# Sixteen copies of the routing gates in DRAM, read back in two half-chunk DMAs, in a fused 1x1 convolution and mixture-of-experts kernel on eight cores

## The chip, the cores and the metric

The kernel runs on one Trainium2 chip, on 8 cores. Each core works alone on 4 of the 32 images with one and the same program. The time is device microseconds of the slowest core. Before the change three runs gave a median of 390.64 us (387.47 to 391.90).

## The reference, cut to what matters

`x` is 32 x 256 x 80 x 80 in float32; a token is one pixel.

```
x_in   = silu(bn1(w1 @ x))                     # 256 -> 128 channels, per token
logits = router_w @ x_in + router_b            # 4 experts
wd     = softmax(logits), the best 2 kept and normalised to sum 1, the other 2 are 0
ye[e]  = silu(ebn[e](center[e] @ x_in))        # 128 -> 128, for e = 0..3 (centre tap of a 3x3 kernel)
mix    = sum over e of wd[e] * ye[e]           # wd[e] is one number per token
out    = silu(bn3(w3 @ mix)) + x               # 128 -> 256
```

The weight `wd[e]` of a token multiplies all 128 channels of `ye[e]`. Channels lie on the 128 partitions and tokens along the free dimension, so each row of 512 weights has to stand on every partition before VectorE can multiply. The change concerns the way by which these weights get there.

## The kernel before, in words

A core's 4 x 6400 tokens are cut into 50 chunks of 512. All engines run a fixed order: for each operation a table (`PE_ORDER`, `ACT_ORDER`, `DVE_ORDER`, `POOL_ORDER`, `SP_ORDER`) says by how many chunks it leads or lags, and `program_order` (L89) sorts by that. An engine then issues its operations strictly in this order, each after its semaphore waits. The router's work goes by pairs of chunks, so there are 25 pairs.

- **TensorE**, per chunk: `conv` (L702, 2 matmuls in float32, 7.88 chunks ahead), `router` (L718, L720), `expert0` to `expert3` (L687, L688, L690, three matmuls each) and `output0`, `output1` (L746).
- **ScalarE**: the silu of tokens (L481), of experts (L496) and of the output (L505).
- **GpSimd**: small steps of the routing, the last sum over experts (L436, `mix`) and the residual add (L441).
- **VectorE**: `turn_logits` (L570), ranks and gaps of the routing, `turn_gates` (L611: the finished weights of a pair of chunks are transposed in blocks of 32 into `weight_T`, 128 partitions x 32 floats), `spread_rows` (L638), and the products: `mul01` (L622, `acc<-ps_y,gates`, experts 0 and 1), `mul23` (L622, `ps_y<-ps_y,gates`, experts 2 and 3) and `add_pairs` (L649).

The gates travel like this. Partition p of `weight_T` holds 32 consecutive tokens of one expert's weights, 128 bytes. `gates_to_rows` (L321), once for a pair, writes these 128 rows to `gates_dram`, so that there each expert's 256 tokens of a half chunk are contiguous; there are two slots, used in turn. `gates_to_all` (L327 to L334), once for each chunk, reads them back: one DMA (L329) brings experts 2 and 3 to partitions 0, 32, 64 and 96 (16 KB), from where `spread_rows` copies them to the other partitions on VectorE, and one DMA (L332) brings experts 0 and 1 to all 128 partitions (512 KB: 128 partitions x 2 halves x 2 KB, all partitions from the same 4 KB). The second counts up `gates_in`, for which `mul01` waits (L631).

All of these DMAs, and all x loads (L313) and output stores (L345) of 512 KB a chunk, are issued by SyncE in one queue. For an even chunk n its order is: `gates_to_rows(n)`, `store(n-6)`, `load(n+11)`, the wait for `gates_out` (the write has landed, L327), `gates_to_all(n)`, `store(n-5)`, `load(n+12)`, `gates_to_all(n+1)`, and then the next pair.

On VectorE `turn_gates(n)` has lead 1.20, and `mul01` and `mul23` have -0.57 and -0.64. So `turn_gates` of one pair stands directly behind the products of the first chunk of the pair before it, and everything on VectorE behind a waiting `mul01` waits too. TensorE may reuse the banks of experts 0 and 1 for chunk n+1 only when `mul01(n)` is done (`low_products`, L731).

Of the kernel before, what the change touches and what calls it, by code (L numbers as in the profile page):

```python
# [21 lines left out]
P = 128  # L22
F32 = mybir.dt.float32
# [10 lines left out]
BLOCK = 32  # L34

QUARTERS = 4
HALF = CHUNK // 2
# [8 lines left out]
GATE_SLOTS = 4  # L46

SPREAD = 2
PAIR_SLOTS = 2


BANKS_UNTIL = 9
# [36 lines left out]
def program_order(leads, chunks, extra=()):  # L89

    timed = [(n - lead + FIRST.get((name, n), 0), i, name, n)
             for i, (name, lead) in enumerate(leads.items()) for n in chunks[name]]
    timed += [(at, -1, name, k) for at, name, k in extra]
    return [(name, n) for _, _, name, n in sorted(timed)]


def moe_conv_kernel(nc, x, params, w1, w_late, out):
# [9 lines left out]
    E = BLOCKS_LATE - CO  # L111
# [10 lines left out]
    with ctx:  # L122
        def sb(name, shape, dt=F32):
            return ctx.enter_context(nc.sbuf_tensor(name, shape, dt))

        def sem(name):
            return ctx.enter_context(nc.semaphore(name))
# [6 lines left out]
        gates = sb("gates", [P, GATE_SLOTS, 2, E, HALF])  # L134
# [36 lines left out]
        half = sb("half", G8)  # L171
# [6 lines left out]
        weight = sb("weight", [P, E, BLOCKS])  # L178
        weight_T = sb("weight_T", [P, PAIR_SLOTS, BLOCK])
        ident = sb("ident", [P, P])  # L180
# [11 lines left out]
        both_lo = router_both[:, :].rearrange("p (q c) -> p q c", q=QUARTERS)[:, :, E:2 * E]  # L192
        hi_alone = router_hi[:, :].rearrange("p (q c) -> p q c", q=QUARTERS)[:, :, 0:E]

        gates_dram = nc.dram_tensor("gates_dram", [PAIR_SLOTS, 2, 2, E, HALF], F32, kind="Internal").ap()


        params_in = sem("params_in")
# [40 lines left out]
        gates_in = [sem(f"gates_in{n}") for n in range(GATE_SLOTS)]  # L239
# [24 lines left out]
        def pair(n):  # L264
            return n // 2

        def parts_of(n):

            parts, at = [], 0
            while at < CHUNK:  # L270
                image, off = (n * CHUNK + at) // HW, (n * CHUNK + at) % HW
                wide = min(CHUNK - at, HW - off)
                parts.append((image, off, at, wide))
                at += wide
            return parts
# [5 lines left out]
        def stored(n):  # L281

            return 16 * sum(len(parts_of(m)) * (1 if m < n_pool_sums else CO)
                            for m in range(n % OUT_CHUNKS, n + 1, OUT_CHUNKS))
# [20 lines left out]
        @block.sync  # L305
        def _(sp):
            def load(n):

                if n >= X_CHUNKS:
                    sp.wait_ge(res_added, n - X_CHUNKS + 1)  # L310
                for image, off, at, wide in parts_of(n):
                    at += n % X_CHUNKS * CHUNK
                    sp.dma_start(x_ring[:, :, at:at + wide], x_v[image, :, :, off:off + wide])\  # L313
                        .then_inc(x_loaded[n % X_CHUNKS], 16)

            def gates_to_rows(n):
                slot = pair(n) % PAIR_SLOTS
                sp.wait_ge(gates_turned, pair(n) + 1)


                sp.dma_start(gates_dram[slot].rearrange("n h e (b c) -> (n h e b) c", c=BLOCK), weight_T[:, slot])\  # L321
                    .then_inc(gates_out, 16)

            def gates_to_all(n):

                if n % 2 == 0:
                    sp.wait_ge(gates_out, 16 * (pair(n) + 1))  # L327
                of_chunk = gates_dram[pair(n) % PAIR_SLOTS, n % 2].unsqueeze(0)
                sp.dma_start(gates[0:P:BLOCK, n % GATE_SLOTS, :, E - SPREAD:],  # L329
                             of_chunk[:, :, E - SPREAD:].to_broadcast([P // BLOCK, 2, SPREAD, HALF]))\  # L330
                    .then_inc(rows_in[n % GATE_SLOTS], 16)
                sp.dma_start(gates[:, n % GATE_SLOTS, :, 0:E - SPREAD],  # L332
                             of_chunk[:, :, 0:E - SPREAD].to_broadcast([P, 2, E - SPREAD, HALF]))\
                    .then_inc(gates_in[n % GATE_SLOTS], 16)  # L334

            def store(n):

                for js in ([slice(0, CO)] if n < n_pool_sums else [slice(j, j + 1) for j in range(CO)]):
                    if n < n_pool_sums:
                        sp.wait_ge(res_added, n + 1)  # L340
                    else:
                        sp.wait_ge(late_added[js.start], n - n_pool_sums + 1)
                    for image, off, at, wide in parts_of(n):
                        at += n % OUT_CHUNKS * CHUNK
                        sp.dma_start(out_v[image, :, js, off:off + wide], out_ring[:, js, at:at + wide])\  # L345
                            .then_inc(out_stored[n % OUT_CHUNKS], 16)

            sp.dma_start(par[:, :], params).then_inc(params_in, 16)
            ops = {"load": load, "gates_to_rows": gates_to_rows, "gates_to_all": gates_to_all, "store": store}
            for n in range(FIRST_LOADS):  # L350
                load(n)
            chunks = {"load": range(FIRST_LOADS, n_chunks), "gates_to_rows": pairs, "gates_to_all": every, "store": every}
            for name, n in program_order(SP_ORDER, chunks):
                ops[name](n)

            for n in range(n_chunks - OUT_CHUNKS, n_chunks):
                sp.wait_ge(out_stored[n % OUT_CHUNKS], stored(n))
# [159 lines left out]
        def _(dve):  # L517
# [90 lines left out]
            def turn_gates(n):  # L608

                dve.wait_ge(weight_made, pair(n) + 1)  # L610
                nc.vector.transpose(weight_T[:, pair(n) % PAIR_SLOTS], weight[:, :, :].rearrange("p e b -> p (e b)"))\  # L611
                    .then_inc(gates_turned, 1)
# [7 lines left out]
            def products(n, e, where):  # L620

                return nc.vector.tensor_tensor(  # L622
                    where.rearrange("p e (h c) -> p e h c", h=2),
                    ps_y[:, e:e + 2].rearrange("p e (h c) -> p e h c", h=2),
                    gates[:, n % GATE_SLOTS, :, e:e + 2].rearrange("p h e c -> p e h c"), ALU.mult)

            def mul01(n):

                if n >= 2:
                    dve.wait_ge(mix_made, n - 1)  # L630
                dve.wait_ge(gates_in[n % GATE_SLOTS], 16 * (n // GATE_SLOTS + 1))  # L631
                dve.wait_ge(y_made[0], n + 1)
                products(n, 0, acc[:, n % 2]).then_inc(low_products, 1)

# [10 lines left out]
            def add_pairs(n):  # L645
# [6 lines left out]
                   "ranks": ranks,  # L652
                   "flips": flips, "halves": halves, "gaps": gaps, "turn_gates": turn_gates, "low_tokens": low_tokens,
                   "mul01": mul01, "mul23": mul23, "add_pairs": add_pairs}
            chunks = dict.fromkeys(ops, pairs) | dict.fromkeys(("spread_rows", "low_tokens", "mul01", "mul23", "add_pairs"), every)
            for name, n in program_order(DVE_ORDER, chunks, [(LATE_LOW_AT[g], "low_late", g) for g in range(2)]):
# [113 lines left out]
def build_program(x_shape, params_shape, w1_shape, late_shape, out_shape):  # L770
    nc = bass.Bass("TRN2", target_bir_lowering=False)

    def given(name, shape):
        return nc.dram_tensor(name, shape, F32, kind="ExternalInput").ap()

    out = nc.dram_tensor("out", out_shape, F32, kind="ExternalOutput").ap()
    moe_conv_kernel(nc, given("x", x_shape), given("params", params_shape), given("w1", w1_shape),
                    given("w_late", late_shape), out)
    return nc
# [31 lines left out]
```

## Time and profile before

| | |
|---|---|
| median of three runs | 390.64 us (387.47 to 391.90) |
| the profiled execution, its own time | 390.16 us |
| span of its slowest core (core 4) | 388.6 us |
| spans of all eight cores | 371.1, 378.7, 373.9, 380.5, 388.6, 381.5, 386.5, 381.5 us |
| mean granted TensorE clock of core 4 | 0.977 |
| TensorE, VectorE, ScalarE, GpSimd busy on core 4 | 92%, 82%, 68%, 61% of the span |
| DMA | 80.8 MB, mean 208 GB/s |

The span runs from the first to the last instruction of the program on one core, and the time of an execution has 1.56 us beside the slowest span. The page and the views are those of core 4 unless another core is named. A share in the row of a DMA queue is the time that its packets took, as a share of the core's 16 DMA engines over the span. A DMA's time to landing starts at its issue and holds the time that it stands in the queue.

### The profile page before, as it was taken

To read this page: it belongs to the slowest core of one execution; us is meant where nothing else is said; L and a number is where in the kernel's file an instruction comes from. 1 tells how busy PE (TensorE), PEld (TensorE's weight loads), DVE (VectorE), ACT (ScalarE), POOL (GpSimd) and SP (SyncE) were. 2 spreads that over 40 slices of the span, in tenths; PEclk is the share of its full clock that TensorE was granted. 3 is DMA by queue.
4 is the path that set the end of the run, shared out by engine and by line. 5 is a ranking of instruction groups with operands and counts; after the bars stand their busy time and mean duration, and the time that the engine had idled before them with its cause. 6 is when DMAs were issued, how large, how long until landed. Compare 5 with 4: busy or idle time off the path is not lost.

```text
span 388.6 us, 5989 instructions; the slowest of 8 cores (371.1 to 388.6 us)
## 1 busy us (share of the span) xinstructions
PE 357.2 (92%) x1231; PEld 217.6 (56%) x1231; DVE 318.9 (82%) x496; ACT 263.5 (68%) x431; POOL 238.4 (61%) x310
## 2 busy tenths in 40 slices
PE   5999999999999999999899999989799999877792
PEld 4456566666656556566456665555366655444460
DVE  3258799999898789898689889878679899997783
ACT  1467677787877677777477868767477777666651
POOL 4333357678576575676566757747466677766743
PEclk9899999999999999999899999999899999999987
DMA  7974747799998977989788888998896667668854
GB/s 192 314 255 116 197 133 214 210 262 199 224 270 194 232 247 188 256 215 222 234 209 235 229 215 247 215 196 178 236 214 198 193 166 177 132 195 164 191 191 162
DMA packets 46587, 80.80 MB, mean 208 GB/s; under 512 B 6472, under 2 KB 8648, under 8 KB 46552
## 3 DMA queue, kind: packets, MB, share of 16 engines
q1 hardware_dynamic: 46264, 79.90, 78.1%
q10 hardware_dynamic: 288, 0.52, 0.5%
q14 instruction: 24, 0.20, 0.2%
q8 instruction: 11, 0.18, 0.2%
HBM read 53.79 MB, written 26.62 MB: 207 GB/s over the span
## 4 chain that ended last, share of the span: by engine, by line
PE 39%; DMA 35%; DVE 10%; issue 8%; ACT 4%; SPq 2%; DVEq 1%; POOL 0%; ACTq 0%; POOLq 0%
DMA gates<-gates_dram 22%; DMA gates_dram<-weight_T 11%; PE ps_tok L702 9%; PE ps_y L687 6%; PE ps_out L746 6%; PE ps_y L690 5%; PE ps_y L688 5%; PE ps_mix L746 4%; DVE ps_y L622 4%; DVE acc L622 3%; ACT ps_y L496 2%; DMA x_ring<-x 2%; PE ps_logits L718 2%; PE ps_logits L720 2%; SPq L329 1%
## 5 line engine op out<-in xcount | busy, mean ns | idle before, releaser
L496 ACT ACTIVATE ps_y<-ps_y,shift 128x512 f32<-128x512 f32 x200 | 132.1, 662 | 32.0 <-PE ps_y L690 28.3
L436 POOL TENSOR_TENSOR mix<-acc 128x512 f32<-128x512 f32 x50 | 64.9, 1297 | 104.1 <-DVE acc L649 104.1
L687 PE MATMUL ps_y<-tok_hi,wT_hi 128*128 128x512 f32 x200 | 105.9, 529 | 18.7 <-DVE acc L622 15.0
L441 POOL TENSOR_TENSOR out_ring<-out_ring,x_ring 128x1024 f32<-128x1024 f32 x48 | 114.1, 2376 | 0.1
L622 DVE TENSOR_TENSOR acc<-ps_y,gates 128x1024 f32<-128x1024 f32 x50 | 61.0, 1220 | 37.0 <-DMA gates<-gates_dram 36.9
L702 PE MATMUL ps_tok<-x_ring,w1T 128*128 128x512 f32 x176 | 84.5, 603 | 1.6 <-DMA x_ring<-x 1.0
L690 PE MATMUL ps_y<-tok_lo,wT_hi 128*128 128x512 f32 x200 | 79.7, 398 | 0.0
L688 PE MATMUL ps_y<-tok_hi,wT_lo 128*128 128x512 f32 x200 | 79.4, 397 | 0.0
L687 PEld LDWEIGHTS ps_y<-tok_hi,wT_hi 128*128 128x128 f32 x200 | 38.4, 192 | 67.8 <-issue 65.2
L638 DVE STREAM_SHUFFLE gates<-gates 128x1024 f32<-128x1024 f32 x50 | 67.3, 1347 | 0.0
L622 DVE TENSOR_TENSOR ps_y<-ps_y,gates 128x1024 f32<-128x1024 f32 x50 | 61.3, 1227 | 6.1 <-ACT ps_y L496 5.8
L649 DVE TENSOR_TENSOR acc<-ps_y,acc 128x1024 f32<-128x1024 f32 x50 | 60.6, 1212 | 0.5 <-issue 0.2
L481 ACT ACTIVATE ps_tok<-ps_tok,shift 128x512 f32<-128x512 f32 x44 | 29.1, 662 | 45.5 <-PE ps_tok L702 45.5
L702 PEld LDWEIGHTS ps_tok<-x_ring,w1T 128*128 128x128 f32 x176 | 33.4, 191 | 43.3 <-issue 41.5
L746 PE MATMUL ps_out<-mix,w3T 128*128 128x512 f32 x100 | 53.4, 617 | 1.1 <-POOL mix L436 1.1
L746 PE MATMUL ps_mix<-mix,w3T 128*128 128x512 f32 x100 | 51.2, 592 | 0.1
L688 PEld LDWEIGHTS ps_y<-tok_hi,wT_lo 128*128 128x128 f32 x200 | 38.4, 192 | 16.1 <-issue 12.1
L505 ACT ACTIVATE out_ring<-ps_out,shift 128x512 f32<-128x512 f32 x50 | 34.5, 690 | 17.5 <-PE ps_out L746 17.5
L690 PEld LDWEIGHTS ps_y<-tok_lo,wT_hi 128*128 128x128 f32 x200 | 38.0, 190 | 8.8
L505 ACT ACTIVATE out_ring<-ps_mix,shift 128x512 f32<-128x512 f32 x50 | 34.4, 688 | 9.7 <-PE ps_mix L746 9.5
L616 DVE TENSOR_TENSOR tok_lo<-ps_tok,tok_hi 128x512 fp32r<-128x512 f32 x44 | 29.8, 677 | 8.0 <-ACT tok_hi L487 8.0
L718 PE MATMUL ps_logits<-tok_hi,router_both 128*128 128x256 f32 x100 | 27.5, 297 | 0.6 <-DVE tok_lo L616 0.6
(75 smaller groups left out, 311.4 us busy)
## 6 DMA issues: line engine op xcount, KB each, us to landing
gates<-gates_dram SPq DMA_DIRECT2D x50, 512.0 KB, 8.1
x_ring<-x SPq DMA_DIRECT2D x48, 512.0 KB, 7.1
out<-out_ring SPq DMA_DIRECT2D x46, 512.0 KB, 5.9
out<-out_ring SPq DMA_DIRECT2D x8, 256.0 KB, 3.2
x_ring<-x SPq DMA_DIRECT2D x4, 256.0 KB, 8.7
gates<-gates_dram SPq DMA_DIRECT2D x50, 16.0 KB
gates_dram<-weight_T SPq DMA_DIRECT2D x25, 16.0 KB, 3.4
late_raw<-w_late ACTq DMA_DIRECT2D x1, 384.0 KB, 6.2
```

The lines of the kernel that those rows point to most:

```text
L436: nc.gpsimd.tensor_tensor(mix[:, n % 2], acc[:, n % 2, 0], acc[:, n % 2, 1], ALU.add)\
L441: nc.gpsimd.tensor_tensor(out_ring[:, :, out_place(n)], out_ring[:, :, out_place(n)], x_ring[:, :, x_place(n)], ALU.add).then_inc(res_adde ...
L496: silu = nc.scalar.activation(ps_y[:, e], ps_y[:, e], ACT.Silu, bias=shift[:, 1 + e:2 + e])
L505: nc.scalar.activation(out_ring[:, j, out_place(n)], output_bank(j)[:, :], ACT.Silu, bias=shift[:, 1 + E + j:2 + E + j]).then_inc(out_silu ...
L622: return nc.vector.tensor_tensor(where.rearrange("p e (h c) -> p e h c", h=2), ps_y[:, e:e + 2].rearrange("p e (h c) -> p e h c", h=2), ga ...
L638: nc.vector.stream_shuffle(rows, rows, [0] * BLOCK).then_inc(rows_spread, 1)
L649: nc.vector.tensor_tensor(acc[:, n % 2], ps_y[:, 2:4], acc[:, n % 2], ALU.add).then_inc(sums_made, 1)
L687: nc.tensor.matmul(where, wT_hi[:, m0 + k], hi[k], start=(k == 0), stop=False)
L688: nc.tensor.matmul(where, wT_lo[:, m0 + k], hi[k], start=False, stop=False)
L690: last = nc.tensor.matmul(where, wT_hi[:, m0 + k], lo[k], start=False, stop=(k == len(hi) - 1))
L702: last = nc.tensor.matmul(token_bank(n)[:, :], w1T[:, k], x_ring[:, k, x_place(n)], start=(k == 0), stop=(k == KC - 1))
L746: nc.tensor.matmul(output_bank(j)[:, :], w3T[:, j], mix[:, n % 2], start=True, stop=True)\
```

## The change

`gates_dram` gets a dimension of 16 copies. `gates_to_rows` writes each partition's 128 bytes 16 times, into every copy, in one DMA; the copies of a slot lie 16 KB apart. `gates_to_all` reads copy p // 8 for partition p, where all partitions read one copy before; its 512 KB go in two DMAs, one for each half chunk, each with rows of 2 KB. The small DMA of experts 2 and 3 takes copies 0 to 3 for its four partitions. `mul01` waits for both DMAs. Nothing else is touched.

```diff
+COPIES = 16
-        gates_dram = nc.dram_tensor("gates_dram", [PAIR_SLOTS, 2, 2, E, HALF], F32, kind="Internal").ap()
+        gates_dram = nc.dram_tensor("gates_dram", [PAIR_SLOTS, COPIES, 2, 2, E, HALF], F32, kind="Internal").ap()
...
-                sp.dma_start(gates_dram[slot].rearrange("n h e (b c) -> (n h e b) c", c=BLOCK), weight_T[:, slot])\
+                sp.dma_start(gates_dram[slot].rearrange("r n h e (b c) -> (n h e b) r c", c=BLOCK),
+                             weight_T[:, slot].unsqueeze(1).to_broadcast([P, COPIES, BLOCK]))\
                     .then_inc(gates_out, 16)
...
-                of_chunk = gates_dram[pair(n) % PAIR_SLOTS, n % 2].unsqueeze(0)
+                of_chunk = gates_dram[pair(n) % PAIR_SLOTS, :, n % 2]
                 sp.dma_start(gates[0:P:BLOCK, n % GATE_SLOTS, :, E - SPREAD:],
-                             of_chunk[:, :, E - SPREAD:].to_broadcast([P // BLOCK, 2, SPREAD, HALF]))\
+                             of_chunk[0:P // BLOCK, :, E - SPREAD:])\
                     .then_inc(rows_in[n % GATE_SLOTS], 16)
-                sp.dma_start(gates[:, n % GATE_SLOTS, :, 0:E - SPREAD],
-                             of_chunk[:, :, 0:E - SPREAD].to_broadcast([P, 2, E - SPREAD, HALF]))\
-                    .then_inc(gates_in[n % GATE_SLOTS], 16)
+                for half in range(2):
+                    sp.dma_start(gates[:, n % GATE_SLOTS, half, 0:E - SPREAD].rearrange("p e c -> p (e c)"),
+                                 of_chunk[:, half, 0:E - SPREAD].rearrange("r e c -> r (e c)").unsqueeze(1)
+                                 .to_broadcast([COPIES, P // COPIES, (E - SPREAD) * HALF]))\
+                        .then_inc(gates_in[n % GATE_SLOTS], 16)
...
-                dve.wait_ge(gates_in[n % GATE_SLOTS], 16 * (n // GATE_SLOTS + 1))
+                dve.wait_ge(gates_in[n % GATE_SLOTS], 32 * (n // GATE_SLOTS + 1))
```

## Rows read from the trace of the kernel before

**Rows 1.** The page: its head, and the busy time of TensorE and of the DMA engines.

```profile
span 388.6 us, 5989 instructions; the slowest of 8 cores (371.1 to 388.6 us)
...
PE 357.2 (92%) x1231; PEld 217.6 (56%) x1231; DVE 318.9 (82%) x496; ACT 263.5 (68%) x431; POOL 238.4 (61%) x310
...
DMA  7974747799998977989788888998896667668854
```

**Rows 2.** Spans and granted clock of three of the cores.

```profile
core 0: 371.1 us, clock 0.996
...
core 2: 373.9 us, clock 0.993
...
core 4: 388.6 us, clock 0.977
```

**Rows 3.** Waits of core 4: total us, times, longest.

```profile
DVE acc L622 <- DMA gates<-gates_dram: 36.9, 25, 3.9
...
PE ps_y L687 <- DVE acc L622: 15.0, 15, 2.7
```

**Rows 4.** Waits of core 2: total us, times, longest.

```profile
DVE acc L622 <- DMA gates<-gates_dram: 15.8, 17, 2.6
```

**Rows 5.** The page, chain that ended last: shares of the span by line.

```profile
DMA gates<-gates_dram 22%; DMA gates_dram<-weight_T 11%; PE ps_tok L702 9%; PE ps_y L687 6%; PE ps_out L746 6%; PE ps_y L690 5%; PE ps_y L688 5%; PE ps_mix L746 4%; DVE ps_y L622 4%; DVE acc L622 3%; ACT ps_y L496 2%; DMA x_ring<-x 2%; PE ps_logits L718 2%; PE ps_logits L720 2%; SPq L329 1%
```

**Rows 6.** The chain in order of time: start us, us, what.

```profile
217.93 4.54 DMA gates_dram<-weight_T
222.53 0.53 SPq L329
223.11 6.54 DMA gates<-gates_dram
...
346.21 1.46 DMA gates_dram<-weight_T
347.73 0.53 SPq L329
...
348.31 7.07 DMA gates<-gates_dram
```

**Rows 7.** Busy time in four stretches of core 4.

```profile
core 4: us, PE busy (x) PEld busy (x) DVE busy (x) ACT busy (x) POOL busy (x), PEclk, DMA share, GB/s
10.00:24.00 14.00, 13.36 (x42) 6.71 (x41) 4.72 (x11) 7.61 (x12) 5.06 (x9) 0.92 0.99 320
358.90:359.15 0.25, 0.25 (x2) 0.00 (x0) 0.25 (x1) 0.25 (x1) 0.00 (x0) 1.00 0.44 66
359.50:360.50 1.00, 1.00 (x5) 0.82 (x6) 1.00 (x2) 0.78 (x2) 1.00 (x1) 1.00 1.02 385
362.60:366.90 4.30, 3.96 (x14) 2.10 (x12) 2.98 (x4) 3.33 (x6) 2.77 (x3) 1.00 1.00 107
```

**Rows 8.** SyncE's DMA issues in order of time near the end: start us, us.

```profile
358.09 0.33 SPq L321 DMA_DIRECT2D gates_dram<-weight_T  x1
358.52 0.38 SPq L345 DMA_DIRECT2D out<-out_ring  x1
...
360.14 0.44 SPq L332 DMA_DIRECT2D gates<-gates_dram  x1
```

**Rows 9.** The page: SyncE's queue, and median us from issue to landing.

```profile
q1 hardware_dynamic: 46264, 79.90, 78.1%
...
gates<-gates_dram SPq DMA_DIRECT2D x50, 512.0 KB, 8.1
...
gates_dram<-weight_T SPq DMA_DIRECT2D x25, 16.0 KB, 3.4
```

**Rows 10.** Issue times on SyncE of what touches gates_dram: ns min/median/max.

```profile
L332 SPq DMA_DIRECT2D gates<-gates_dram x50: 363/438/1055, 29.0 to 361.7; - x50
L321 SPq DMA_DIRECT2D gates_dram<-weight_T x25: 332/332/343, 26.7 to 358.1; - x25
```

**Rows 11.** Busy time by stage of core 4 (columns as in Rows 7).

```profile
41.00:108.00 67.00, 66.52 (x239) 41.52 (x237) 62.07 (x95) 51.03 (x84) 41.72 (x57) 1.00 0.80 211
108.00:320.00 212.00, 203.41 (x704) 124.73 (x703) 181.49 (x280) 151.46 (x250) 138.85 (x176) 0.98 0.85 218
320.00:372.00 52.00, 42.58 (x148) 25.77 (x146) 45.64 (x62) 34.71 (x55) 34.41 (x37) 0.99 0.74 179
```

## The prediction, made before the changed kernel had run

> **What bounds the kernel now.** I read the page's head first, then the cores, the waits, the chain, and last the stretches in which single DMAs can be seen alone. TensorE is busy for 92% of the slowest core's span and the DMA engines for seven to nine tenths of most slices [rows 1], so the page alone names no bound. The cores do the same work on as much data and yet take 371.1 to 388.6 us [rows 2]; something that varies costs the slow ones up to 17 us. The waits say what: on core 4 `mul01` waits 25 times for its gates, as often as there are pairs, 36.9 us in all, and TensorE in turn waits 15.0 us for `mul01` [rows 3]. On core 2, 14.7 us faster, the same wait is 15.8 us [rows 4]. 14.7 us of span for 21.1 us of wait: about 0.7 us per microsecond, the rate I use below.
>
> The chain agrees: 22% of the span is the read of gates, 11% the write before it [rows 5]. In order of time the path is write, SyncE's issue, read, `mul01`, and then the next pair's write, since `turn_gates` stands behind `mul01` on VectorE. In the middle it is 4.54 + 0.53 + 6.54 us, near the end 1.46 + 0.53 + 7.07 us [rows 6].
>
> Why is the read so slow? Near the end there are no x loads left, and one write, one store and one read can be told apart by their issues [rows 8]. While the store runs (359.5 to 360.5), the engines are full and move 385 GB/s. While the read of gates runs (362.6 to 366.9), they are as full (share 1.00) and move 107 GB/s. The x loads of the start, as large and in rows as long, move 320 GB/s with all engines full [rows 7]. The gates' destination is laid out like that of x; what differs is the source, the same 4 KB for all 128 partitions. So the 16 engines get in each other's way on that address.
>
> **The change part by part.** Step 1, the read. L329 and L332 together carry 528 KB (540,672 bytes): at 107 GB/s 5.05 us, at the store's 385 GB/s 1.40 us. Read alone, it should gain 3.6 us, and its landing of 7.07 us come down to 3.4. Over the whole run the excess is smaller. The queue's packets took 78.1% of 16 engines [rows 9], and its 79.9 MB at the store's 385 / 1.02 = 377 GB/s would take 212 us, 54.5% of the span. The remaining 23.6%, 92 us, over 50 reads is 1.83 us each. I take 1.8 us for a read in the middle and 3.6 us near the end; the bounds are nothing (the copies collide as the one did) and 3.6 us everywhere.
>
> Step 2, the write. It had 128 rows of 128 bytes, 8 for each engine, and gets 2048, 128 for each. In the 0.25 us in which the rows of one write pass, the engines are busy for 0.44 x 0.25 x 16 = 1.76 us, 13.8 ns a row [rows 7]. 120 rows more on each engine are 1.65 us, which I take, as this row is the operation itself. The lower end is 256 KB at the store's rate, 0.7 us; the upper end takes the whole 0.25 us as the pace of 8 rows, 31 ns, so 3.75 us. Besides, SyncE's issue of 128 rows takes 0.33 us and that of 256 rows 0.36 to 0.44 us [rows 10], 0.24 to 0.83 ns a row: 0.5 to 1.6 us for 1920 more, I take 1.0. It is late where the queue is empty, near the end; in the middle the write stands 3.4 - 1.46 = 1.9 us in the queue anyway [rows 6, 9], and the issue lies beside that. Behind the write on SyncE stand a store and a load with many microseconds of slack, and they would stand behind it on the engines too.
>
> Here the Trainium skill speaks against the change: "DMA: Bandwidth & Descriptors", Specifications, wants transfers of at least 512 bytes, since smaller ones make a DMA engine read, modify and write. By an estimate from that rule a row could cost twice what it does, 27.5 ns, so 3.3 us more per write, a middle sum of +0.7 us and 402 us, on the side of rival (c). The trace's 13.8 ns [rows 7] show no such surcharge, but only for 8 rows in a burst.
>
> Step 3, the queue. The read of the odd chunk stands before the next write in the same queue. It gets 1.8 us shorter, and of the 1.9 us of standing I let half of that, 0.9 us, go. If nothing stood there at all, up to 1.8 us would go; if it was all loads and stores, nothing.
>
> Step 4, two DMAs for one. The second issue is 0.36 to 0.44 us on SyncE [rows 10]. In the middle, store and load issued before the read are still on the engines, so 0.1 us; near the end 0.4 us.
>
> Sum for a pair in the middle: +1.65 - 1.8 - 0.9 + 0.1 = -0.95 us. Near the end: +1.65 + 1.0 - 3.6 + 0.4 = -0.55 us. Bounds of the middle: from -4.6 us (0.7 - 3.6 - 1.8 + 0.1) to +3.85 us.
>
> From there to time: 25 waits of 1.5 us in the mean get about 0.9 us shorter, some 22 us less wait, times 0.7 is -15 us. Is there room? In 41 to 108 us TensorE starts 239 matmuls in 67 us, 3.57 per us, and is never idle; from 108 to 320 us it starts 704, which at that pace would need 197.4 us instead of 212 [rows 11]. So 14.6 us can be got there, and some more after 320 us, where it is idle for 9.4 of 52 us. What is late next is TensorE itself. 388.6 - 15 = 373.6 us of span and 1.56 us around it are 375 us for the profiled execution. Its 390.16 us stand 0.5 us below the median of the runs, so I leave it at 375.0 us, 4.0% below the median.
>
> **The rivals.** (a) *Half of it.* The faster reads let stores and loads move forward into the same engines, or the starts of the slower cores hold them; the wait gets 0.45 us shorter per pair, the time 382.5 us. For it: several cores lose as much in VectorE's fixed order as in the gates. Against: the wait is the one that differs between the cores.
>
> (b) *The write eats the gain.* With +2.6 us instead of +1.65 us the middle's sum is nought, 390 us; that is the point from which it decides. That is 21.7 ns a row, between my two readings of the same row (13.8 and 31).
>
> (c) *The write is dearer than all it buys*, the other side: at 31 ns a row the sum is +3.75 - 1.8 - 0.9 + 0.1 = +1.15 us for a pair, 25 x 1.15 x 0.7 = +20 us, so 410 us. The place is the write's landing, behind which SyncE holds the read back (L327); 2048 rows in a row have never been seen in this trace.
>
> (d) *The change does not do what it says*: 16 copies at a pitch of 16 KB meet at the same place in memory as one address did. Then reads stay as they are and each pair pays the write, +1.65 + 0.1 = 1.75 us, times 25, 44 us of wait, times 0.7 to 1: 421 to 434 us. Against it: the partitions of x lie 6400 floats apart, so those 16 apart are 25 x 16 KB apart, and these loads run at 320 GB/s [rows 7]; no run here shows copies 16 KB apart themselves.
>
> **How the numbers follow.** The forecast, 366 to 380 us, has 0.54; (a), up to 386.7 us, 0.13; (b), within 1%, 0.10; (c) 0.12; (d) 0.11. One per cent is about what a measurement of this kernel can tell from no change. Faster by over 1% is the forecast and (a), 0.67; the same 0.10; slower 0.23. The range: from 366 us (388.6 - 14.6 - 9.4 + 1.56, all that the stages of [rows 11] leave to be got) to 400 us, which takes in (a), (b) and the cheap part of (c) and leaves about 0.2 out. The likeliest case's own range is 366 to 380 us.
>
> **What would show it.** Step 1: a stretch near the end with only the read of gates on full engines at well over 250 GB/s, and the read's median landing at 5 to 6.5 us instead of 8.1. Step 2: the write near the end lands in 3.5 to 4.5 us instead of 1.46; the queue's share of the engines falls, as 23.6% go and 1.65 x 25 = 41 us, 11%, come. Step 3: the write's median landing stays under 5 us. The sum: the wait of `mul01` for gates falls on the slowest core from 36.9 to some 15 us, and the spans of the cores move together. I am wrong if the read still shows about 107 GB/s (d), or if the write's landing is above 6 us (c).

## The result, and the profile after

The changed kernel takes 427.16 us (median of five runs, 424.25 to 433.98) where the kernel before takes 390.64: a ratio of 1.094, 95% interval 1.088 to 1.100. It is slower by 9.4%, where 4% faster was forecast.

The page of the changed kernel, its slowest core:

```profile
span 422.7 us, 6039 instructions; the slowest of 8 cores (413.5 to 422.7 us)
...
PE 362.7 (86%) x1231; PEld 214.6 (51%) x1231; DVE 328.9 (78%) x496; ACT 264.7 (63%) x431; POOL 237.7 (56%) x310
...
DMA  7984788999898989889979989989999765676663
...
q1 hardware_dynamic: 95064, 86.05, 81.2%
...
DMA gates<-gates_dram 39%; DMA gates_dram<-weight_T 22%; DVE ps_y L627 7%; SPq L332 3%; SPq L336 3%; DMA x_ring<-x 2%; PE ps_tok L707 2%; PE ps_out L751 1%; PE ps_out L707 1%; DVE acc L627 1%; DVE weight_T L616 1%; PE ps_y L692 1%; ACT ps_y L501 1%; PE ps_y L695 1%; PE ps_y L693 1%
...
gates<-gates_dram SPq DMA_DIRECT2D x100, 256.0 KB, 7.1
...
gates_dram<-weight_T SPq DMA_DIRECT2D x25, 256.0 KB, 4.0
```

Against [rows 1, 5, 9]: TensorE's share fell from 92% to 86%, and the way of the gates grew from a third of the chain to 61% (39% read, 22% write), with 6% of SyncE's own issues of these reads. The write lands in 4.0 us instead of 3.4. The queue's packets took 81.2% of 422.7 us, 343 us of each engine, against 78.1% of 388.6, 303.5 us. By the prediction's 13.8 ns a row the longer writes account for 41 us of it, and then 302 us are left: over the whole run the reads have gained nothing in packet time.

Waits, total us, times and longest (answering to [rows 3]; `mul01` is L627 here):

```profile
DVE acc L627 <- DMA gates<-gates_dram: 51.3, 24, 4.7
...
PE ps_y L692 <- DVE acc L627: 36.0, 23, 4.7
...
DVE gates L643 <- DMA gates<-gates_dram: 9.8, 11, 1.6
```

The wait for gates grew from 36.9 to 51.3 us, TensorE's wait behind it from 15.0 to 36.0, and `spread_rows` (L643) now waits for its small read too.

The chain in order of time, start and us (answering to [rows 6]), in the middle and near the end:

```profile
211.06 5.61 DMA gates_dram<-weight_T
216.73 0.56 SPq L332
...
217.34 0.53 SPq L336
...
217.92 6.29 DMA gates<-gates_dram
...
227.46 2.18 SPq L350
...
348.91 3.91 DMA gates_dram<-weight_T
352.88 0.56 SPq L332
353.49 0.96 SPq L336
354.50 5.47 DMA gates<-gates_dram
```

The path of a pair is now 5.61 + 0.56 + 0.53 + 6.29 us, about 13.1 with the gaps, where it was 11.7. Near the end the read with its issues takes 0.56 + 0.96 + 5.47 us, 7.0, where it was 0.53 + 7.07, 7.6: there it did gain a little. At 227 us a store (L350), issued right behind a write of 2048 rows, holds SyncE for 2.18 us.

Four stretches near the end (columns as in [rows 7]): one pair's write, the first half chunk of its read, what came behind that, and the next pair's write.

```profile
336.75:338.05 1.30, 1.30 (x6) 0.73 (x5) 1.30 (x4) 1.05 (x3) 0.77 (x1) 1.00 1.16 183
...
342.00:344.50 2.50, 2.49 (x12) 1.52 (x11) 2.50 (x6) 2.21 (x5) 0.98 (x2) 1.00 0.57 100
344.50:346.00 1.50, 1.50 (x7) 1.24 (x7) 1.50 (x2) 1.40 (x3) 1.40 (x2) 1.00 1.04 376
...
349.75:352.25 2.50, 2.50 (x10) 1.69 (x9) 2.50 (x6) 2.25 (x5) 2.02 (x5) 1.00 0.75 113
```

The first half comes at 100 GB/s, as slowly as the old read (107 GB/s), with the engines counted as busy for only 0.57. Behind it they are full at 376 GB/s; these 564 KB are more than the second half's 256 KB, so the store issued behind the read is among them. The two writes are alike, 2048 rows each, but one passes in about 1.3 us and the next in about 2.5 us.

### The profile page after: what moved, and what is told of

The parts are those of the page before. It is cut to its first block, busy times and chain, and to the rows that moved or that the text cites. A ratio compares the mean times of both kernels' runs of the same rounds, so it can differ in the third digit from the quotient of the medians.

```text
span 422.7 us, 6039 instructions; the slowest of 8 cores (413.5 to 422.7 us)
## 1 busy us (share of the span) xinstructions
PE 362.7 (86%) x1231; PEld 214.6 (51%) x1231; DVE 328.9 (78%) x496; ACT 264.7 (63%) x431; POOL 237.7 (56%) x310
## 3 DMA queue, kind: packets, MB, share of 16 engines
q1 hardware_dynamic: 95064, 86.05, 81.2%
## 4 chain that ended last, share of the span: by engine, by line
DMA 64%; DVE 10%; issue 8%; SPq 8%; PE 7%; ACT 1%; DVEq 1%; POOL 0%; ACTq 0%; POOLq 0%
DMA gates<-gates_dram 39%; DMA gates_dram<-weight_T 22%; DVE ps_y L627 7%; SPq L332 3%; SPq L336 3%; DMA x_ring<-x 2%; PE ps_tok L707 2%; PE ps_out L751 1%; PE ps_out L707 1%; DVE acc L627 1%; DVE weight_T L616 1%; PE ps_y L692 1%; ACT ps_y L501 1%; PE ps_y L695 1%; PE ps_y L693 1%
## 5 line engine op out<-in xcount | busy, mean ns | idle before, releaser
L692 PE MATMUL ps_y<-tok_hi,wT_hi 128*128 128x512 f32 x200 | 100.0, 500 | 40.0 <-DVE acc L627 36.0
L627 DVE TENSOR_TENSOR acc<-ps_y,gates 128x1024 f32<-128x1024 f32 x50 | 61.3, 1225 | 51.3 <-DMA gates<-gates_dram 51.3
L707 PE MATMUL ps_tok<-x_ring,w1T 128*128 128x512 f32 x176 | 85.5, 609 | 7.8 <-DVE tok_lo L621 6.4
L643 DVE STREAM_SHUFFLE gates<-gates 128x1024 f32<-128x1024 f32 x50 | 67.8, 1357 | 0.1
L627 DVE TENSOR_TENSOR ps_y<-ps_y,gates 128x1024 f32<-128x1024 f32 x50 | 61.4, 1229 | 3.9 <-ACT ps_y L501 3.8
L707 PEld LDWEIGHTS ps_tok<-x_ring,w1T 128*128 128x128 f32 x176 | 32.5, 192 | 53.1 <-issue 50.1
L582 DVE TENSOR_SCALAR beats<-diff 128x128 f32<-128x128 f32 x25 | 32.7, 1307 | 2.3 <-POOL diff L401 2.3
```

What stands on the lines that cost most here:

```text
L627: return nc.vector.tensor_tensor(where.rearrange("p e (h c) -> p e h c", h=2), ps_y[:, e:e + 2].rearrange("p e (h c) -> p e h c", h=2), ga ...
L643: nc.vector.stream_shuffle(rows, rows, [0] * BLOCK).then_inc(rows_spread, 1)
L692: nc.tensor.matmul(where, wT_hi[:, m0 + k], hi[k], start=(k == 0), stop=False)
L707: last = nc.tensor.matmul(token_bank(n)[:, :], w1T[:, k], x_ring[:, k, x_place(n)], start=(k == 0), stop=(k == KC - 1))
```

## The experiments

Each ratio is to the kernel before, run on the same chip beside it; its medians there lie between 387.98 and 395.94 us, so the runs are best compared by their ratios.

**Where the copies lie.** The changed kernel with another pitch, and nothing else. 18 KB:

```diff
-        gates_dram = nc.dram_tensor("gates_dram", [PAIR_SLOTS, COPIES, 2, 2, E, HALF], F32, kind="Internal").ap()
+        gates_dram = nc.dram_tensor("gates_dram", [PAIR_SLOTS, COPIES, 9, 2 * HALF], F32, kind="Internal").ap()
+        gates_dram = gates_dram[:, :, 0:8].rearrange("s r (n h e) (u c) -> s r n h (e u) c", n=2, h=2, u=2)
```

> The changed kernel with its 16 copies 18 KB apart instead of 16 KB. Theory A (copies 16 KB apart meet at the same place in memory, as one address did): reads of gates near the end run at 350 GB/s or more from their first row, their median landing falls from 7.1 to about 5 us, the time from 427 to 375-395 us. Theory B (what was written just before is slow to read back, wherever it lies): nothing changes, 420-433 us, landing about 7 us. Theory C (one engine that reads the same row 8 times in a row is slow): nothing changes either.

390.13 us, ratio 0.990 (0.986 to 0.994). The page and the waits of this run:

```profile
q1 hardware_dynamic: 95064, 86.05, 81.3%
...
gates<-gates_dram SPq DMA_DIRECT2D x100, 256.0 KB, 5.5
...
gates_dram<-weight_T SPq DMA_DIRECT2D x25, 256.0 KB, 3.9
```

```profile
DVE gates L644 <- DMA gates<-gates_dram: 16.6, 12, 2.4
DVE acc L628 <- DMA gates<-gates_dram: 10.1, 11, 1.6
```

And near the end a read with the store behind it (the stretch moves 735 KB, more than the read's 512 KB), with the engines full:

```profile
340.50:343.00 2.50, 1.47 (x5) 0.56 (x3) 2.50 (x3) 1.93 (x4) 1.88 (x1) 1.00 0.97 294
```

The ratio falls from 1.094 to 0.990, some 40 us, by 2 KB of padding for each copy. The write lands as before (3.9 us); a half chunk's read lands in 5.5 us instead of 7.1. Theory A holds, B and C fall: these copies are as fresh, and each row is still read eight times. The wait of `mul01` is 10.1 us on the slowest core, where the kernel before had 36.9, and yet that core's span is 388.1 us against 388.6; `spread_rows` (L644) now waits 16.6 us. The stretch's 294 GB/s is short of theory A's 350.

17 KB (`[PAIR_SLOTS, COPIES, 17, HALF]`), and 16.25 KB (`[PAIR_SLOTS, COPIES, 65, HALF // 4]`):

> The changed kernel with its copies 17 KB apart. If one KB is enough to take them apart: as with 18 KB, about 390 us, read landing 5.5 us. If the place in memory is chosen by bits above 1 KB alone, so that pairs of copies still meet: 395-415 us, landing 6-6.5 us.

> The changed kernel with its 16 copies 16.25 KB apart, so that the 2 KB rows of neighbouring copies overlap in their place by seven eighths. If a place is 256 bytes wide and copies spread over sixteen of them are enough: 390-395 us. If places are 1 KB or wider: between, 400-425 us.

390.40 us, 0.990 (0.983 to 0.997), and 400.97 us, 1.012 (1.006 to 1.018), with reads that land in 5.5 and 6.1 us. One KB is enough; 256 bytes give most of it back, and the time lies at the lower edge of the second case expected.

**One address, or fresh data.** The kernel before, with the large read taken from x: one place for all partitions (shown), or a row of its own for each (`x_rows` itself). Experts 0 and 1 are then weighted by numbers of x.

```diff
+    x_rows = x.rearrange("b c h w -> (b c) (h w)")[0:P, 0:CHUNK * 2]\
+        .rearrange("p (h e c) -> p h e c", h=2, e=2)
...
-                             of_chunk[:, :, 0:E - SPREAD].to_broadcast([P, 2, E - SPREAD, HALF]))\
+                             x_rows[0:1].to_broadcast([P, 2, E - SPREAD, HALF]))\
```

> The kernel before, but the 512 KB read of gates 0 and 1 takes its 4 KB from one place of x, which nobody writes, for all partitions; experts 0 and 1 are so weighted by numbers of x. Everything else, the write and the wait for it too, stays. Theory A and the prediction's own (16 engines on one address): as slow as before, median landing about 8 us, 387-393 us. Theory B (freshly written is slow): landing 5-6.5 us, reads at over 300 GB/s, 368-378 us.

> As the run with one place of x, but each partition reads 4 KB of its own row of x (rows 25.6 KB apart); experts 0 and 1 are weighted by numbers of x. Theories A and B: landing 5-6.5 us, reads at over 300 GB/s near the end, 368-378 us. If this is as slow as before (387-393 us), the source is not what makes the read slow, and the destination or the queue is.

One place: 394.81 us, 1.000 (0.997 to 1.002). Own rows: 371.35 us, 0.941 (0.938 to 0.945). The second, with its waits:

```profile
q1 hardware_dynamic: 46264, 79.90, 72.1%
...
gates<-x SPq DMA_DIRECT2D x50, 512.0 KB, 6.7
```

```profile
DVE gates L640 <- DMA gates<-gates_dram: 2.6, 4, 1.2
DVE acc L624 <- DMA gates<-x: 1.9, 2, 1.0
```

So the reading of [rows 7] was right: many engines on one address make the read slow, and data that nobody has written is read no faster from one place. With the collision gone the wait for gates is 1.9 us, and what remains is TensorE, as predicted. But the gain in packet time is 303.5 - 0.721 x 369.9 = 36.8 us, 0.74 us a read, not 1.83.

One address does not make every read as slow as 107 GB/s, though. In the kernel before, the odd chunk's read behind [rows 7] was issued at 361.74 us, with a store ahead of it, and landed 9.8 us later. The stretch around its landing, with the columns of [rows 7]:

```profile
368.00:372.00 4.00, 2.70 (x9) 1.89 (x9) 3.90 (x5) 1.32 (x2) 0.40 (x2) 0.83 1.05 340
```

The stretch of the first read in [rows 7] moved 460 KB, less than that read's own 512 KB. So the store and the odd chunk's read passed together between 366.9 and 371.6 us, and at 107 GB/s that read's 512 KB alone would have taken 4.9 us. What makes the pair's first read the slow one was not tried.

**The write alone.** The kernel before with 16 copies written (the diff's two lines) and the old read, from copy 0:

> The kernel before with only the write of 16 copies; the read is the old one, one DMA from copy 0. The write's own price in the loop. The prediction's price (1.65 us in the middle, 2.65 near the end, 0.7 to 1 us of time for one of wait, 25 pairs): 420-440 us. If the changed kernel's reads gain anything, this is slower than its 427 us; if they gain nothing, 415-427 us. The write near the end lands in 3-4 us instead of 1.46 us.

432.47 us, 1.097 (1.091 to 1.103), some 38 us or 1.5 us for each pair, as expected. The changed kernel's reads (1.094) have paid back next to nothing of it.

**What is left between 371 and 390 us.** Own rows of x with the write of 16 copies, and own rows of x with the read split in two:

> The run with own rows of x for the gates of experts 0 and 1, and besides the write of 16 copies 16 KB apart. The reads are fast here, so this asks what is left between 371 us (own rows of x, one write) and 390 us (copies 18 KB apart). Theory W (the write's 1.65 us and its late landing make it up): 383-392 us, write landing about 3.9 us, and the wait of mul01 comes back to 8 us or more. Theory S (the two DMAs for one, 0.58 us each on SyncE, make it up): 371-376 us.

> The run with own rows of x, one write, and the read of 512 KB split into two DMAs of one half chunk each. Theory W: 370-374 us. Theory S: 380-390 us.

385.38 us, 0.978 (0.968 to 0.988), and 371.58 us, 0.942 (0.937 to 0.948). The wait of `mul01` in the first of them:

```profile
DVE acc L626 <- DMA gates<-x: 12.8, 14, 1.9
```

Theory W: the write makes up 14 of the 19 us; the other 5 are not accounted for. Beside reads that do not collide the same write thus costs 14 us, not 38. The split costs nothing where the reads are not on the path. On the path the chain counts 0.53 to 0.96 us for it at each pair; how much of that is the split's own was not tried.

**The write cut by chunk.** Copies 18 KB apart; `gates_to_rows` writes partitions 0 to 63, and SyncE writes partitions 64 to 127 after the even chunk's reads:

```diff
+            def odd_gates_to_rows(n):
+                slot = pair(n) % PAIR_SLOTS
+                rows = slice(P // 2, P)
+                sp.dma_start(gates_dram[slot, :, 1].rearrange("r h e (b c) -> (h e b) r c", c=BLOCK),
+                             weight_T[rows, slot].unsqueeze(1).to_broadcast([P // 2, COPIES, BLOCK]))\
+                    .then_inc(gates_out, 16)
...
-                if n % 2 == 0:
-                    sp.wait_ge(gates_out, 16 * (pair(n) + 1))
+                sp.wait_ge(gates_out, 16 * (n + 1))
```

> Copies 18 KB apart, and the write cut in two: the rows of the even chunk (partitions 0 to 63) first, those of the odd chunk only after SyncE has issued the even chunk's reads. Theory W: the write on the path has 64 rows an engine instead of 128, lands 0.7-1.2 us sooner, and 25 pairs give 12-20 us back where they wait: 373-383 us. Theory S: no change to the run with 18 KB, 388-392 us. If the odd chunk's write now stands before something that waits, 385-395 us.

394.73 us, 0.994 (0.988 to 1.000): no better than the run with 18 KB (0.990). SyncE's own waits, in an execution of 398.47 us, suggest why:

```profile
SPq L338 <- DMA gates_dram<-weight_T: 146.2, 50, 4.6
SPq L321 <- DVE weight_T L624: 12.7, 8, 8.6
```

SyncE now waits for a landing with every chunk, 146.2 us in all (39.3 us in the run with 18 KB), and much less for `turn_gates` (12.7 us against 115.3): its queue itself has become the late part, and the next pair's write stands behind it. The run says nothing on the write's price.

**Fewer copies, read in turn.** Copies 17 KB apart, partition p reads copy p % COPIES, with four, eight and two copies (with two, the small read of experts 2 and 3 takes copy 0 for its four partitions):

```diff
-COPIES = 16
+COPIES = 4
...
-                                 of_chunk[:, half, 0:E - SPREAD].rearrange("r e c -> r (e c)").unsqueeze(1)
-                                 .to_broadcast([COPIES, P // COPIES, (E - SPREAD) * HALF]))\
+                                 of_chunk[:, half, 0:E - SPREAD].rearrange("r e c -> r (e c)").unsqueeze(0)
+                                 .to_broadcast([P // COPIES, COPIES, (E - SPREAD) * HALF]))\
```

> Four copies 17 KB apart instead of sixteen, partition p reads copy p % 4, so each engine goes through all four in turn. The write has 32 rows an engine instead of 128, about 1.2 us less on the path. If four places are enough for 16 engines that get out of step: reads as with 17 KB and 16 copies (landing 5.5 us), 372-382 us. If the engines stay in step and meet at the same copy: reads as slow as before, landing 7 us or more, 388-400 us.

> The same with eight copies, p % 8; 64 rows an engine in the write. If four are enough: 376-386 us, a little slower than four for the longer write. If it takes more than four places: faster than four, 378-388 us. In step: 390-405 us.

> Two copies 17 KB apart, p % 2 (the small DMA of experts 2 and 3 takes copy 0 for its four partitions, as before the change); 16 rows an engine in the write, which is some 0.2 us shorter than with four. If two places take most of the meeting away: 371-376 us, as with four. If the engines meet at two places half as badly as at one: landing 6-7 us, 378-388 us.

Four: 373.89 us, 0.943 (0.939 to 0.948). Eight: 377.59 us, 0.954 (0.947 to 0.960). Two: 386.66 us, 0.992 (0.985 to 0.998), its reads landing in 6.6 us. With four copies the chain that ended last is TensorE's again:

```profile
PE ps_tok L708 18%; PE ps_y L693 10%; PE ps_y L694 10%; PE ps_y L696 10%; PE ps_out L752 9%; PE ps_mix L752 8%; DMA gates<-gates_dram 4%; PE ps_logits L724 3%; PE ps_logits L726 3%; ACT ps_y L502 2%; DMA gates_dram<-weight_T 2%; DVE acc L655 2%; DVE acc L628 1%; DVE ps_y L628 1%; DMA par<-params 1%
```

```profile
DVE acc L628 <- DMA gates<-gates_dram: 9.6, 10, 2.1
```

This version leaves no work out and beats both kernels: 5.7% under the one before. Against 16 copies at 17 KB it changes two things at once, the number of copies with the length of the write and the order of reading; the order alone was not tried.

## Why the prediction was wrong

**The bound, right.** The gates' way through DRAM sets the time, and the read on the path is slow because all engines read one address: one place in x costs the same (1.000), own rows save 5.9%, and then TensorE is what is late.

**Step 1, the read: this is the step that failed, in two ways.** First, the copies 16 KB apart meet as one address did. That is rival (d), which had 0.11 and 421 to 434 us; 427.16 us were measured, and the pitch alone takes the ratio from 1.094 to 0.990. It is the first half chunk of a pair that shows it (100 GB/s). What I set against (d) does not carry: of the partitions of x only those 16 apart lie a multiple of 16 KB apart, while of the copies every one does. "DMA: Bandwidth & Descriptors", Latency and other measured facts, of the Trainium skill, tells of such a loss at row pitches of 2 MiB and more and none at 512 KiB, of an added 4 KiB that cures it and an added 192 bytes that do not. Here the cure is of that kind (1 KB is enough, 256 bytes give most of it), but the loss stands at 16 KB already, in reads of one small block, with each row read eight times over.

Second, the size: 1.8 us a read. The 92 us of excess packet time came from holding all traffic against one store near the end of the run, and were put down to the reads alone; with own rows the queue's packets still take 0.721 x 369.9 = 267 us, where that rate gives 212. A read without collision saves 0.74 us (own rows; 303.5 - 0.689 x 369.3 = 49 us, 0.98 us, with the split), not 1.83. With 0.74 to 0.98 in step 1 and half of it in step 3, the prediction's sum is +0.64 to +0.28 us for a pair instead of -0.95: no gain, where the copies at 17 and 18 KB show 1% (0.990). Even at a good pitch 16 copies, read in this order, gave 390 us and not 375.

**Step 2, the write, right in size, not in all its terms.** Alone it costs 1.5 us of time per pair, where 1.65 us of wait at 0.7 to 1 was 1.2 to 1.65. It takes 3.91 us to land near the end, where the chain shows it (3.5 to 4.5 expected), and 4.0 us in the median (under 5 expected). Its rows pass at two paces, though: 1.30 us for 128 rows an engine is 10 ns a row, and the next pair's 2.50 us are 20 ns, close to the 21.7 ns of rival (b). Why the two differ was not tried. The doubled 27.5 ns a row, estimated in the prediction from "DMA: Bandwidth & Descriptors", Specifications, of the Trainium skill, is reached by neither pace.

The issue of 2048 rows takes SyncE 0.36 us, and not the 1.3 that I had worked out. But the time turns up in the next issue: the store behind the write takes 0.87 to 3.03 us, 2.04 in the median of 21 pairs, where it took 0.38 before; with four copies it takes 0.45. In the middle of the run, where I had let the issue lie beside the write's time in the queue, it stands in the chain (2.18 us at 227 us).

**Step 3, the queue,** stays open. The write hardly stands in the queue any more: its landing is 4.0 us in the median against 3.91 near the end, where it was 3.4 against 1.46. But the pairs have also moved from 388.6 / 25 = 15.5 us apart to 422.7 / 25 = 16.9, and no run tells the two apart.

**Step 4, the two DMAs:** nothing where the reads are off the path (371.58 against 371.35 us); on the path it stays open, with up to 0.96 us of SyncE at a pair in the chain.

**From wait to time: 0.7 us of span for one of wait does not hold either.** At 18 KB `mul01` waits 10.1 us, less than the 15 us that were to go with 375 us, and the span of that core is 388.1 us. Part of the wait has moved to `spread_rows` (16.6 us); a smaller wait at one line is no saving by itself.

**The other rivals.** (c), the dear write, did not come. (b) is what copies at a good pitch do: the write eats what the read gains. (a) was not met.

## What to carry to other kernels

When many partitions read one small block of DRAM, ask what such a read costs from places that do not meet, by reading other data of the same shape: here that gave 371 us, with TensorE as the next limit, and it needs no copies. Copies helped here only at a pitch off 16 KB, and a few of them, read in turn, gave more than many; eight in turn took about 1% longer than four, and each copy's small rows are paid on the very path that is to be shortened. A stretch with full engines and few GB/s shows that this read collides; whether the others do has to be read from their own stretches, and not from the whole queue's share against its best rate.

## What the hardware showed that was not expected

- Between 16 copies, a pitch of 16 KB lets the first half chunk of a read come at 100 GB/s; at 18 KB a stretch with such a read and a store moves 294 GB/s. Pitches of 16, 16.25, 17 and 18 KB give ratios of 1.094, 1.012, 0.990 and 0.990.
- Colliding reads can leave the engines idle in the records: share 0.57 in the changed kernel, 1.00 in the one before, at the same rate.
- 2048 rows of 128 bytes passed in 1.30 us in one write and in 2.50 us in the next. Their issue took SyncE 0.36 us against 0.33 for 128 rows, and the issue behind it 2.04 us in the median against 0.38.
- Four copies read in turn brought the kernel to 0.943, eight to 0.954, two only to 0.992.
